# Attention gate rows of the first two groups of heads made earlier in a block, with a second buffer for them

## The chip, the core and the metric

The kernel runs on one core of a Trainium2 chip. The metric is the device time of one execution in microseconds (us). Three runs of the kernel before took 712.25, 712.70 and 713.23 us; the median is 712.7 us. The profile is that of one more execution, which took 712.6 us; its span, from the first to the last instruction, is 710.8 us.

## The reference, cut to what matters

One layer of attention without softmax over 2048 tokens of width 128 (16 heads of 8 columns), and then a mixture of experts (8 experts, 2 for each token, and a shared one). The part that matters here is the gate of the queries:

```python
q = _l2norm(split_heads(x_norm @ Wq)); k = _l2norm(split_heads(x_norm @ Wk)); v = split_heads(x @ Wv)
resonance = jax.nn.sigmoid((jnp.einsum('bhtd,bhsd->bhts', q, k) - THRESH) * SHARP)
gate_q = jnp.einsum('bhtd,d->bht', q, gq)
gate_k = jnp.einsum('bhsd,d->bhs', k, gk)
modulation = resonance * gate_q[..., :, None] * gate_k[..., None, :]
collapse = jnp.einsum('bhts,bhsd->bhtd', modulation, v)
# ... collapse @ Wo + bo, layer norm, residual; then for each token
out = out + comb[:, e:e + 1] * _swiglu(xn, gate_up_w[e], down_w[e])   # e = 0..7, two of them not zero
out = out + _swiglu(xn, shared_gate_up_w, shared_down_w)
```

Since `gate_q` does not depend on the key, the kernel multiplies the sum over the keys by it at the end, once per head and query.

## The kernel before, in words

The 2048 queries are cut into 4 blocks of 512 (index `i`). A block has 64 rounds (index `k`): 4 groups of 4 heads, and 16 tiles of 128 keys for each group. A round has three steps. TensorE makes the scores of 4 heads into two pairs of PSUM banks (three pairs are used in turn). ScalarE makes two sigmoids of 128x1024 from them. TensorE multiplies the sigmoids by the values and adds them up in the PSUM bank `AV`. In the order of TensorE's program, a round holds the scores of round `k` and the values of round `k - 1`.

At the end of a group, VectorE multiplies `AV` by the gate rows of the group and writes the product to `coll` (`collapse`, L1259 to L1267; in VectorE's order it stands in the first round of the next group). The gate rows are made by two matmuls from the queries of the group, `qT[:, g]`, into the PSUM bank `GB` (`gate_rows`, L887 to L894); VectorE copies them from there to the tile `gate_q` (`gates`, L1546 to L1550). The list `GATE_ROUNDS` says in which round of a block this is done for each of the four groups: 15, 31, 47 and 60. There is one tile `gate_q`, so the copy of a group waits for the product of the group before.

While the attention of block `i` runs, the experts' work for block `i - 1`, already through attention, is done in the same rounds, in an order written out by hand. For `i` from 1 to 3:

- Round 1: the last part of the output projection; VectorE then does bias, layer norms and residual (`attention_out`).
- Rounds 8 and 9: the normed tokens are turned, and the router's logits are made. In round 9 VectorE picks the two experts (`choose`, ending with `mask`) and scales the rows for the experts (`rows_scaled`, two operations of 128x512, L1321 and L1322).
- Round 11: TensorE counts the tokens of each expert with the mask (`rank`, L940 and L942). VectorE works out the place of each row (`places`, L1360 to L1375; after L1366 the bank is free) and splits the rows into high and low halves (`rows_split`, L1327 and L1329). GpSimd then scatters the rows to DRAM by these places, in eight indirect DMAs (L631), and SyncE loads them back as tiles of one expert each.
- Rounds 23 to 60: the parts of the experts' units, three per unit: the gate matmuls, the turn of a tile with the down matmuls of an earlier unit, and the up matmuls. VectorE clips the gate (L1384), multiplies (L1391), copies turned tiles (L1411), writes the down result (L1422) and splits the hidden rows (L1401 a cast to the high half, L1403 the low half). GpSimd makes the product of the two factors (L657) and ScalarE the second sigmoid (L728).
- The ten parts of a block's units that don't fit before round 60 are carried to the next block's rounds 5 and 13 to 20 (`CARRIED`). So block 1 has none of them, and blocks 2 and 3 have them. The shared expert is done in rounds 21 and 22.

All of this, the gate rows, the projection, the routing, the rank and the experts' parts, shares the one bank `GB` until the tail. The function that uses it next on TensorE is handed a list `readers`, the semaphores that say that VectorE has read what was in the bank, and waits for them first. After `gate_rows` that is `gateb_copied`; after `route` it is `diff_ready`; after `rank` it is `place_ready`. Each engine runs its instructions in order; in one round of VectorE's program the routing steps and parts come first, then `collapse`, then `gates`.

Block 0 has no experts' work: in its rounds VectorE finds the largest weights (from round 17), makes scales and splits the weights (from round 33). Its first eight rounds lie inside the prologue that makes queries, keys and values. Behind the last block stands a tail with the rest of the experts.

Of the kernel before, what the change touches and what calls it, by code (L numbers as in the profile page):

```python
# [21 lines left out]
P = 128  # L22
# [6 lines left out]
NG = H // G  # L29
TB = 512  # L30
SUB = TB // P
NB = T // TB
ST = T // P
# [12 lines left out]
QK_SCALE = 64.0  # L46
# [8 lines left out]
ALU = mybir.AluOpType  # L55
# [20 lines left out]
OUT_ROUND, TURN_ROUND, ROUTE_ROUND, RANK_ROUND = 1, 8, 9, 11  # L76
FINISH_ROUNDS = (38, 41, 44, 50, 53, 56, 59)
FIRST_PART, LAST_PART = 23, 60
# [1 line left out]
SPLIT_SHARED_ROUND = 14  # L80
SHARED_PARTS = {0: 21, 1: 21, 2: 22}
PROJECT_ROUND = LAST_PART + 1
GATE_ROUNDS = (ST - 1, 2 * ST - 1, 3 * ST - 1, LAST_PART)


MAX_ROUND, BOUND_ROUND, SCALE_ROUND, SPLIT_ROUND = 17, 26, 29, 33
# [34 lines left out]
def build(nc, x, wqkv, vecs, consts, ident16, wo, router, gu, down, out):  # L121
    ctx = ExitStack()
    with ctx:
        def sb(name, shape, dt=F32):
            return ctx.enter_context(nc.sbuf_tensor(name, shape, dt))

        def sem(name):
            return ctx.enter_context(nc.semaphore(name))
# [9 lines left out]
        vg = sb("vg", [P, ST, H, HD])  # L138
        qT = sb("qT", [P, NG, TB], F16)
        coll = sb("coll", [P, NG, TB])  # L140
        gate_q = sb("gate_q", [P, TB])
        gq_parts = sb("gq_parts", [P, 8])
        gq16 = sb("gq16", [P, 3], BF16)
        gm_a = sb("gm_a", [P, P], BF16)
# [108 lines left out]
        AV = ctx.enter_context(nc.psum_tensor("AV", [P, TB], F32))  # L253
        GB = ctx.enter_context(nc.psum_tensor("GB", [P, TB], F32))
# [64 lines left out]
        gateb_copied = sem("gateb_copied")  # L319
        coll_ready = sem("coll_ready")  # L320
# [139 lines left out]
        def wait(eng, s, value):  # L460

            if not isinstance(value, int) or value > 0:
                eng.wait_ge(s, value)
# [338 lines left out]
        def _(pe):  # L802
# [84 lines left out]
            def gate_rows(i, g, readers):  # L887

                free(readers)
                if i == 0 and g == 0:  # L890

                    pe.wait_ge(setup, 7)
                nc.tensor.matmul(GB[:], gm_a[:], qT[:, g, :], start=True, stop=False)
                nc.tensor.matmul(GB[:], gm_b[:], qT[:, g, :], start=False, stop=True).then_inc(gateb_mm, 1)  # L894
# [130 lines left out]
            def unit_part(i, u, part, readers):  # L1025

                if part == 0:
                    return gate(i, u, readers)
                if part == 2:
                    return up(i, u, readers)  # L1030
                read = []
                if u > LAG:
                    read += hidden_out(i, u - LAG, readers)
                if turned_with(u):
                    read += turn_tiles(i, u, [] if u > LAG else readers)
                return read

            def rounds(i, experts, first=0):

                readers = [(gateb_copied, i * NG)] if experts else [(qk_copied, 4 * NB)]  # L1040
                for k in range(first, ROUNDS):
# [26 lines left out]
                    for j, u, part in parts[1:]:  # L1068
                        readers = unit_part(j, u, part, readers)
                    if k in GATE_ROUNDS:  # L1070
                        g = GATE_ROUNDS.index(k)
                        gate_rows(i, g, readers)
# [63 lines left out]
        def _(dve):  # L1136
            v = nc.vector
# [122 lines left out]
            def collapse(i, g):  # L1260

                dve.wait_ge(av_mm, i * ROUNDS + (g + 1) * ST)
                dve.wait_ge(gateb_copied, i * NG + g + 1)
                if g == 0:

                    wait(dve, proj_mm, i)
                v.tensor_tensor(coll[:, g, :], AV[:], gate_q[:], ALU.mult).then_inc(coll_ready, 1)  # L1267

            def attention_out(i, link):

# [275 lines left out]
            def gates(i, g):  # L1546

                dve.wait_ge(gateb_mm, i * NG + g + 1)
                wait(dve, coll_ready, i * NG + g)
                v.tensor_scalar(gate_q[:], GB[:], 1.0 / QK_SCALE, None, ALU.mult).then_inc(gateb_copied, 1)  # L1550

            def rounds(i, experts):
                for k in range(ROUNDS):
# [25 lines left out]
                    if k % ST == 0 and k > 0:  # L1579
                        collapse(i, k // ST - 1)  # L1580
                    elif k == 0 and i > 0:
                        collapse(i - 1, NG - 1)
                    if k in GATE_ROUNDS:
                        gates(i, GATE_ROUNDS.index(k))
                    if i > 1 and k in FINISH_ROUNDS:
# [3 lines left out]
            for i in range(1, NB):  # L1589
                rounds(i, True)  # L1590
            collapse(NB - 1, NG - 1)
            attention_out(NB, link)
            expert_in(NB)
# [68 lines left out]
```

## Time and profile before

| what | value |
|---|---|
| median of three runs | 712.7 us |
| the profiled execution / its span | 712.6 us / 710.8 us |
| TensorE busy (matmuls) | 610.6 us, 86% of the span |
| ScalarE busy | 565.1 us, 80% |
| VectorE busy | 412.7 us, 58% |
| GpSimd busy | 164.6 us, 23% |
| the sigmoids of the scores, on ScalarE | 512, mean 1065 to 1068 ns |
| the copy of the gate rows, L1550 on VectorE | 16, mean 690 ns |
| mean granted clock of TensorE | 0.953 of full speed |

In rows of the trace, PE is TensorE, PEld its loads of weights, DVE is VectorE, ACT is ScalarE and POOL is GpSimd. Times are microseconds from the start of the span. A sigmoid of 128x1024 lasts about a microsecond by its row, but the next one starts before it ends. Values of 4 heads stand as one row of eight matmuls. Blocks 0 to 3 begin to make scores at about 37 (inside the prologue), 181, 317 and 457 us; the tail begins at about 600 us.

### The profile page before, as it was taken

To read this page: it belongs to the slowest core of one execution; us is meant where nothing else is said; L and a number is where in the kernel's file an instruction comes from. 1 tells how busy PE (TensorE), PEld (TensorE's weight loads), DVE (VectorE), ACT (ScalarE), POOL (GpSimd) and SP (SyncE) were. 2 spreads that over 40 slices of the span, in tenths; PEclk is the share of its full clock that TensorE was granted. 3 is DMA by queue.
4 is the path that set the end of the run, shared out by engine and by line. 5 is a ranking of instruction groups with operands and counts; after the bars stand their busy time and mean duration, and the time that the engine had idled before them with its cause. 6 is when DMAs were issued, how large, how long until landed. Compare 5 with 4: busy or idle time off the path is not lost.

```text
span 710.8 us, 15316 instructions
## 1 busy us (share of the span) xinstructions
PE 610.6 (86%) x5928; PEld 256.5 (36%) x5928; DVE 412.7 (58%) x1105; ACT 565.1 (80%) x663; POOL 164.6 (23%) x149
## 2 busy tenths in 40 slices
PE   3587999999999999999999999999999997159830
PEld 2453211112222344442333444423334443148830
DVE  6876184930552555427735566376455564768984
ACT  1578899999999999989989999899899995015520
POOL 1123000000022221200514311006143210063862
PEclk9889999999999999999999999999999999568985
DMA  8600001630024344430344544204434442059711
GB/s 322 245 30 31 30 9 19 256 122 1 9 91 136 120 143 118 139 94 1 124 131 134 156 126 141 92 1 138 141 116 137 143 124 75 0 181 371 272 46 48
DMA packets 47639, 82.02 MB, mean 115 GB/s; under 512 B 5456, under 2 KB 25168, under 8 KB 47568
## 3 DMA queue, kind: packets, MB, share of 16 engines
q1 hardware_dynamic: 45088, 76.31, 32.7%
q0 software_dynamic: 2048, 4.20, 2.1%
q8 instruction: 47, 0.77, 0.4%
q10 hardware_dynamic: 432, 0.54, 0.3%
q14 instruction: 24, 0.20, 0.1%
HBM read 64.59 MB, written 16.45 MB: 114 GB/s over the span
## 4 chain that ended last, share of the span: by engine, by line
PE 72%; DVE 12%; issue 6%; POOL 4%; ACT 4%; DMA 2%; POOLq 0%; DVEq 0%
PE AV L883 37%; PE GB L957 14%; PE S L869 7%; PE UO L869 3%; PE GB L904 2%; ACT res L753 2%; POOL work L657 2%; DVE gate_q L1550 1%; DVE coll L1267 1%; DVE work L1391 1%; PE GB L952 1%; PE UO L849 1%; POOL xs_dram L631 1%; POOL res L645 1%; PE GB L829 1%
## 5 line engine op out<-in xcount | busy, mean ns | idle before, releaser
L753 ACT ACTIVATE res<-S 128x1024 f32<-128x1024 f32 x348 | 349.1, 1065 | 23.1 <-PE S L869 11.2
L883 PE MATMUL AV<-res,vg 128*8 128x512 f32 x2048 | 304.2, 595 | 1.8 <-DVE coll L1267 1.8
L753 ACT ACTIVATE res<-UO 128x1024 f32<-128x1024 f32 x164 | 175.1, 1068 | 8.3 <-PE S L869 6.7
L657 POOL TENSOR_TENSOR work<-work 128x512 f32<-128x512 f32 x64 | 81.5, 1275 | 280.2 <-DVE work L1391 278.7
L869 PE MATMUL S<-qT,kT 32*128 32x512 f16 x696 | 104.0, 387 | 2.7 <-ACT res L753 2.2
L1384 DVE TENSOR_SCALAR work<-GB,scl 128x512 f32<-128x512 f32 x55 | 44.5, 809 | 63.2 <-PE GB L957 62.3
L957 PE MATMUL GB<-xT,gu_ring 128*128 128x128 f16 x1044 | 74.0, 221 | 6.0 <-DVE gate_q L1550 2.3
L869 PEld LDWEIGHTS S<-qT,kT 32*128 32x128 f16 x696 | 25.8, 91 | 144.0 <-ACT res L753 91.9
L728 ACT ACTIVATE work<-work,scl 128x512 f32<-128x512 f32 x64 | 46.8, 732 | 37.3 <-DVE work L1384 30.2
L631 POOL DMA_INDIRECT xs_dram<-xrow,slot x32 | 32.4, 1013 | 188.7 <-issue 145.6
L957 PEld LDWEIGHTS GB<-xT,gu_ring 128*128 128x128 f16 x1044 | 59.1, 98 | 25.8 <-issue 17.4
L869 PE MATMUL UO<-qT,kT 32*128 32x512 f16 x328 | 63.6, 384 | 0.0
L883 PEld LDWEIGHTS AV<-res,vg 128*8 128x8 f32 x2048 | 36.7, 87 | 72.6 <-ACT res L753 30.3
L1403 DVE TENSOR_TENSOR hid_lo<-work,hid_hi 128x512 f16<-128x512 f32 x64 | 49.4, 772 | 3.3 <-ACT hid_hi L743 1.8
L1391 DVE SCALAR_TENSOR_TENSOR work<-work,scl,GB 128x512 f32<-128x512 f32 x45 | 33.6, 746 | 27.5 <-PE GB L957 27.3
L1550 DVE TENSOR_SCALAR gate_q<-GB 128x512 f32<-128x512 f32 x16 | 11.0, 690 | 51.6 <-PE GB L894 51.6
L869 PEld LDWEIGHTS UO<-qT,kT 32*128 32x128 f16 x328 | 15.4, 90 | 67.3 <-ACT res L753 45.7
L957 PE MATMUL GB<-dn_ring,hid_hi 128*128 128x128 f16 x320 | 31.4, 220 | 3.0 <-issue 1.6
L1267 DVE TENSOR_TENSOR coll<-AV,gate_q 128x512 f32<-128x512 f32 x16 | 11.0, 690 | 36.5 <-PE AV L883 36.5
L1411 DVE COPY xT<-GB 128x256 f16<-128x256 f16 x45 | 12.8, 291 | 32.9 <-PE GB L952 30.1
L957 PE MATMUL GB<-dn_ring,hid_lo 128*128 128x128 f16 x160 | 28.9, 219 | 0.0
L957 PEld LDWEIGHTS GB<-dn_ring,hid_hi 128*128 128x128 f16 x320 | 23.0, 98 | 13.7 <-issue 11.5
(254 smaller groups left out, 689.9 us busy)
## 6 DMA issues: line engine op xcount, KB each, us to landing
gu_ring<-gu_dram SPq DMA_DIRECT2D x48, 512.0 KB, 3.4
dn_ring<-dn_dram SPq DMA_DIRECT2D x52, 256.0 KB, 2.9
work<-in_gu SPq DMA_DIRECT2D x8, 512.0 KB, 10.6
gu_dram<-gu_ring SPq DMA_DIRECT2D x8, 512.0 KB, 2.6
kT<-gu_dram SPq DMA_DIRECT2D x8, 512.0 KB, 6.2
ys_dram<-work SPq DMA_DIRECT2D x45, 64.0 KB, 2.7
work<-in_down SPq DMA_DIRECT2D x8, 256.0 KB, 11.0
dn_dram<-dn_ring SPq DMA_DIRECT2D x8, 256.0 KB, 2.9
```

The lines of the kernel that those rows point to most:

```text
L631: nc.gpsimd.indirect_dma_start(xs_dram, bass.IndirectOffsetOnAxis(ap=slot[:, i % 2, n:n + 1], axis=0), xrow[:, n % SUB, :], None).then_inc ...
L657: nc.gpsimd.tensor_tensor(hid[u % 2], prod[u % 2], sg[u % 2], ALU.mult).then_inc(hid_ready, 1)
L728: nc.scalar.activation(sg[c % 2], gate_c[c % 2], ACT.Sigmoid, scale=scale(S_SIG)).then_inc(sg_ready, 1)
L753: nc.scalar.activation(res[:, k % 2, 2 * half:2 * half + 2, :].rearrange("p h t -> p (h t)"), score_banks(i, k, half).rearrange("p h t -> ...
L869: mm = nc.tensor.matmul(banks[:, j % 2, :], kT[r, g, s * P:(s + 1) * P], qT[r, g, :], start=True, stop=True)
L883: mm = nc.tensor.matmul(AV[32 * j:32 * j + HD, :], vg[:, s, G * g + j, :], res[:, k % 2, j, :], start=s == 0, stop=s == ST - 1)
L957: mm = nc.tensor.matmul(bank, w, v, start=first and n == 0, stop=last and n == 2)
L1267: v.tensor_tensor(coll[:, g, :], AV[:], gate_q[:], ALU.mult).then_inc(coll_ready, 1)
L1384: v.tensor_scalar(gate_c[u % 2], gate_bank(i, u), scale(S_HI), scale(S_LO), ALU.min, ALU.max).then_inc(gate_clipped, 1)
L1391: v.scalar_tensor_tensor(out=prod[u % 2], in0=gate_c[u % 2], scalar=scale(S_PROD), in1=up_bank(i, u), op0=ALU.mult, op1=ALU.mult).then_inc ...
L1403: v.tensor_tensor(hid_lo[:, n % LAG], hid[u % 2], hid_hi[:, n % LAG], ALU.subtract).then_inc(hid_split, 1)
L1550: v.tensor_scalar(gate_q[:], GB[:], 1.0 / QK_SCALE, None, ALU.mult).then_inc(gateb_copied, 1)
```

## The change

The tile `gate_q` gets two buffers, used by groups 0 and 2 and by groups 1 and 3. The copy of a group therefore waits for the product of two groups before. And the gate rows of group 0 and group 1 are made in rounds 10 and 12 of the block, instead of 15 and 31. Groups 2 and 3 keep rounds 47 and 60. Both hold for all four blocks.

```diff
-GATE_ROUNDS = (ST - 1, 2 * ST - 1, 3 * ST - 1, LAST_PART)
+GATE_ROUNDS = (RANK_ROUND - 1, RANK_ROUND + 1, 3 * ST - 1, LAST_PART)
...
-        gate_q = sb("gate_q", [P, TB])
+        gate_q = sb("gate_q", [P, 2, TB])
...
-                v.tensor_tensor(coll[:, g, :], AV[:], gate_q[:], ALU.mult).then_inc(coll_ready, 1)
+                v.tensor_tensor(coll[:, g, :], AV[:], gate_q[:, g % 2], ALU.mult).then_inc(coll_ready, 1)
...
                 dve.wait_ge(gateb_mm, i * NG + g + 1)
-                wait(dve, coll_ready, i * NG + g)
-                v.tensor_scalar(gate_q[:], GB[:], 1.0 / QK_SCALE, None, ALU.mult).then_inc(gateb_copied, 1)
+                wait(dve, coll_ready, max(i * NG + g - 1, 0))
+                v.tensor_scalar(gate_q[:, g % 2], GB[:], 1.0 / QK_SCALE, None, ALU.mult).then_inc(gateb_copied, 1)
```

`ST` is 16 and `RANK_ROUND` is 11. On TensorE the two gate matmuls stand at the end of their round, behind the values; in round 10 the bank's last user is `route`, in round 11 `rank` comes after them, and in round 12 the second two matmuls come after `rank`. In blocks 2 and 3 the next user after these is the carried part of round 13.

## Rows read from the trace of the kernel before

**Rows 1.** The page, its parts 1 and 4: busy us (share) xcount; chain by engine.

```profile
PE 610.6 (86%) x5928; PEld 256.5 (36%) x5928; DVE 412.7 (58%) x1105; ACT 565.1 (80%) x663; POOL 164.6 (23%) x149
...
PE 72%; DVE 12%; issue 6%; POOL 4%; ACT 4%; DMA 2%; POOLq 0%; DVEq 0%
```

**Rows 2.** Windows: stretch, length, busy us per engine, granted clock, DMA share, GB/s.

```profile
335.00:364.00 29.00, 27.48 (x292) 10.54 (x291) 18.89 (x58) 25.96 (x31) 10.77 (x10) 1.00 0.40 120
```

**Rows 3.** Timeline, block 1, rounds 31 and 32: start, us, engine, line, operation [idle before <-releaser].

```profile
243.86 0.75 DVE L1391 SCALAR_TENSOR_TENSOR work<-work,scl,GB 128x512 f32<-128x512 f32 x1 [0.94 <-PE GB L957]
...
244.73 0.39 PE L893 MATMUL GB<-qT,gm_a 128*128 128x512 f16 x1
...
245.27 0.39 PE L869 MATMUL S<-qT,kT 32*128 32x512 f16 x4
245.37 0.69 DVE L1550 TENSOR_SCALAR gate_q<-GB 128x512 f32<-128x512 f32 x1 [0.76 <-PE GB L894]
245.70 1.94 ACT L753 ACTIVATE res<-S 128x1024 f32<-128x1024 f32 x2 [1.26 <-PE S L869]
...
246.12 0.84 PE L957 MATMUL GB<-xT,gu_ring 128*128 128x128 f16 x12 [0.46 <-DVE gate_q L1550]
```

**Rows 4.** Timeline of ScalarE, block 1, first activations of rounds 12 and 16.

```profile
204.74 1.05 ACT L753 ACTIVATE res<-UO 128x1024 f32<-128x1024 f32 x1
...
212.36 1.02 ACT L753 ACTIVATE res<-S 128x1024 f32<-128x1024 f32 x1 [0.15 <-PE UO L869]
```

**Rows 5.** Timeline of ScalarE, block 0: rounds 10 and 11, 13, and 16.

```profile
80.65 1.94 ACT L753 ACTIVATE res<-S 128x1024 f32<-128x1024 f32 x2
...
85.17 1.08 ACT L753 ACTIVATE res<-UO 128x1024 f32<-128x1024 f32 x1
...
90.98 1.02 ACT L753 ACTIVATE res<-UO 128x1024 f32<-128x1024 f32 x1 [0.15 <-PE S L869]
```

**Rows 6.** Chain that ended last, block 0, rounds 16 and 32: start, us, what.

```profile
90.95 1.02 PE AV L883 x8
...
120.54 1.02 PE AV L883 x8
```

**Rows 7.** Timeline of VectorE, block 2, rounds 9 to 15.

```profile
336.13 0.17 DVE L1341 TENSOR_TENSOR tdiff<-top 128x4 f32<-128x4 f32 x1
...
338.38 0.69 DVE L1322 TENSOR_TENSOR work<-work,grow 128x512 f32<-128x512 f32 x1
339.10 0.19 DVE L1360 TENSOR_TENSOR full<-GB,const_sb 128x32 f32<-128x32 f32 x1
...
340.27 0.19 DVE L1366 SCALAR_TENSOR_TENSOR place<-starts,GB 128x32 f32<-128x32 f32 x1
...
342.85 0.81 DVE L1384 TENSOR_SCALAR work<-GB,scl 128x512 f32<-128x512 f32 x1
...
347.26 0.74 DVE L1391 SCALAR_TENSOR_TENSOR work<-work,scl,GB 128x512 f32<-128x512 f32 x1
```

**Rows 8.** Timeline of TensorE, block 2: rank, scores of 12, parts of 13 and 16.

```profile
338.20 0.40 PE L940 MATMUL GB<-mask,id 128*128 128x8 f16 x10
...
339.75 0.39 PE L869 MATMUL S<-qT,kT 32*128 32x512 f16 x2
...
341.92 0.84 PE L957 MATMUL GB<-xT,gu_ring 128*128 128x128 f16 x12
...
349.45 0.84 PE L957 MATMUL GB<-xT,gu_ring 128*128 128x128 f16 x12 [0.46 <-DVE gate_q L1550]
```

**Rows 9.** Timelines of GpSimd and VectorE, block 2: products, VectorE beside them.

```profile
328.36 1.28 POOL L657 TENSOR_TENSOR work<-work 128x512 f32<-128x512 f32 x1 [22.86 <-DVE work L1391]
328.39 1.27 DVE L427 TENSOR_SCALAR small<-small 128x4 int32<-128x4 int32 x1
329.70 0.17 DVE L428 TENSOR_SCALAR small<-small 128x4 int32<-128x4 int32 x1
...
355.33 1.27 POOL L657 TENSOR_TENSOR work<-work 128x512 f32<-128x512 f32 x1
...
356.84 0.42 DVE L1401 CAST hid_hi<-work 128x512 f16<-128x512 f32 x1
```

## The prediction

> **What bounds the kernel now.** I read the page first: TensorE is busy for 86% of the span and ScalarE for 80%, and TensorE carries 72% of the chain that ended last [rows 1]. The windows give full granted clock through the middle of the run, also where TensorE stands still for parts of a microsecond [rows 2], so a stall there costs its own length and no clock. Then I read timelines, since 16 small steps are moved. Two regimes show. In block 0, and in rounds 4 to 20 of block 1, ScalarE sets the pace: two activations of 0.917 us per round, 1.833 us, with TensorE waiting. Where expert parts run (rounds 21 to 63, and from 13 on in blocks 2 and 3), TensorE's stream of scores, one expert part and values sets it; ScalarE waits [rows 3].
>
> What the moved step costs today: the two matmuls push the next scores back 0.54 us (244.73 to 245.27). In a round with an expert part the next part must then wait for VectorE to read the shared bank GB: the copy runs 245.37 to 246.06 and the part starts at 246.12 [rows 3]. Without the step, scores would start at 244.73 and the part 0.33 us later, at 245.06 (VectorE's read for the part before ended at 244.61 [rows 3]). Cost: 1.06 us. I followed ScalarE through the next three rounds with that shift: its 1.26 us of idle time [rows 3] shrinks to 0.72 and no values wait for it, so the 1.06 us arrives in full. In the ScalarE regime the cost is smaller: the activations that should be four rounds apart (4 x 1.833 = 7.33) are 212.36 - 204.74 = 7.62 apart across round 15 of block 1, 0.29 us [rows 4]; in block 0 it is 90.98 - 85.17 - 5.50 = 0.31 us [rows 5], and 120.54 - 90.95 = 29.59 against 16 x 1.833 = 29.33 gives 0.26 us for a whole group with its gate step [rows 6].
>
> **What is removed.** Round 31: 1.06 us in each of blocks 1, 2, 3 (the same pattern stands in all three), 0.26 in block 0. Round 15: 0.29 in block 1, 0.31 in block 0; in blocks 2 and 3 it is part of the count below. The second buffer itself removes no wait that binds: the copy follows the earlier product by several rounds on the same engine.
>
> **What is added, blocks 2 and 3.** I write block 2's times; block 3 repeats them about 140.66 us later. The copy of round 10 stands on VectorE behind the routing and the row scaling. The latter ends at 338.38 + 0.69 = 339.07 [rows 7].
> - Round 10: TensorE's gate matmuls need only the logits read (difference done at 336.30 [rows 7]); they run 337.67 to 338.21, no wait.
> - Round 11: the rank matmuls use GB, so they now wait for the copy: 339.10 + 0.69 + 0.05 = 339.84, where they stood at 338.20 [rows 7, 8]. A wait of 1.30 us (scores(11) would leave TensorE at 338.54). Behind the rank stand values(10) and scores(12) on TensorE, and the whole of the placing on VectorE.
> - Scores(12) follow after 0.43 of rank and 0.98 of values: 341.25 against 339.75 [rows 8], +1.50. ScalarE idles about 1.2 us.
> - Round 12: values(11) now find their inputs ready (0.97 instead of 1.51 us), end at 342.55; placing reads GB from 340.38 and frees it 1.36 later (its first and sixth steps, 339.10 and 340.27 + 0.19 [rows 7]), at 341.74, so the second gate matmuls do not wait: 342.55 to 343.09. Scores(13) end their issue at 343.42.
> - Round 13: the carried expert part needs GB, but the copy stands behind placing and the row split, a stretch of 342.85 - 339.10 = 3.75 us [rows 7]: it starts at 340.38 + 3.75 = 344.13 and ends at 344.82. The part starts at 344.87 instead of 341.92 [rows 8]: a stall of 1.45, lateness +2.95.
> - Rounds 13 to 16: in the old order part 16 starts 349.45 - 341.92 = 7.53 us after part 13 [rows 8]; that holds round 15's gate step and its wait. In the new order the steps sum to 6.22: part and values 1.75, scores and part of round 14 1.09, values 0.98, scores and part of round 15 1.10, values 0.97, scores 0.33 us. VectorE's late clip product moves from 347.26 [rows 7] to 350.20 and ends at 350.95, just in time. Part 16 starts at 351.09: +1.64.
> - Round 19: GpSimd's queue. Its scatters start with the row split, 1.2 us late, and its product waits for the clip product at 350.95, so the second four scatters end late and the next product starts at about 357.63 (5.15 us after 352.48) instead of 355.33, and ends at 358.90. VectorE's cast to the high half, before at 356.84, stood clear of it [rows 9]; moved by 1.64 it would be due at 358.47, inside the product. When this happened elsewhere, an operation that takes 0.17 took 1.27 us and ended with GpSimd's product [rows 9]. If the cast is held so, it starts at 358.90, +0.43, and the down matmuls of round 20, which wait for its result, pass that on. Bounds: 0 (not held) and 1.27 - 0.17 = 1.10 (held for a whole product). I take 0.43, from where the two would stand.
>
> By the Trainium skill (SBUF — State Buffer, section "Who interferes with whom") a VectorE cast between SBUF tiles in a two-port mode and a GpSimd instruction exclude each other, and the one that starts first keeps the port to its end. The row of 1.27 us agrees; whether this cast is such an operation no row shows. By that rule the total is the one below; with the cast free it is 0.86 less.
>
> So blocks 2 and 3 each: +1.64 + 0.43 - 1.06 = +1.01 us.
>
> **Blocks 1 and 0.** Block 1 has no carried parts. Its rank waits as in block 2 (the same offsets 135.70 us earlier), so scores(12) come at 205.55 and the first activation of round 12 at 205.98 against 204.74 [rows 4]: +1.24. From there ScalarE is the pace again and the second gate step hides: values(11) found their inputs ready, and TensorE is back in time. Minus 0.29, minus 1.06: -0.11. Block 0 has no routing. Round 10: scores(11) come 0.54 later, and the first activation at 81.76 instead of 80.65 + 0.91 = 81.56 [rows 5]. Round 12 pushes scores(13) to 85.26, the activation to 85.69 against 85.17 [rows 5]: +0.52. Minus 0.31 and 0.26: -0.05.
>
> **Nothing else moves.** Scatter and tile loads come about 1.3 us later in block 1, 2.3 in blocks 2 and 3, while the tiles' first use is 0.95 and 2.07 later; the loads had over a microsecond in hand, so I take nothing for that. SP stages the next block's rows after the group's last scores, as before, and its weight loads run rounds ahead. Past the middle, the lateness carries to the end one for one.
>
> **Sum.** -0.05 - 0.11 + 2 x 1.01 = +1.86 us on the profiled execution's 712.6 us (span 710.8 and 1.8 around it): 714.5. The median of the runs shown is 712.7, 0.1 from that, and I leave the figure.
>
> **The rivals.**
> 1. Cast not held: the two stalls and the gains alone, 1.86 - 0.86 = +1.0, 713.6. For it: in none of this cast's places in the trace is it long, but it never meets the product there. Against it: the row of 1.27 us.
> 2. Faster: the lateness of blocks 2 and 3 is taken up by round 21. Rounds 17 to 20 hold waits of the down matmuls on VectorE; should these be waits for something that did not move, +2.07 vanishes and the gains of round 31 stand: -0.05 - 0.11 - 2.12 = -2.3, 710.3. It decides on when part 16 starts: with +0.2 or less instead of +1.64 it comes true. Against it: they follow values and copies of the same chain, which move along. A half way house, with the copy at round 13 not in the way, is 2 x 1.45 less than forecast: 711.6.
> 3. Late tiles: the scatter's lateness passes the microsecond in hand, so the first tiles of blocks 2 and 3 are turned late, up to 0.7 us each: 715.9.
> 4. The change does not do what it says, the copies cost as much in one round as in the other: 712.6.
>
> **Chances and range.** Forecast 0.46, rival 1 0.27, rival 2 with its half way house 0.12, rival 3 0.09, rival 4 0.06. What a measurement of this kernel can tell from no change is about 0.2%, 1.4 us: 711.3 to 714.1. The forecast lies 0.4 us beyond, rival 1 0.5 inside, so each gives some of its chance to the other side, about evenly: slower 0.51, same 0.36, faster 0.13. The forecast's own range is 713.8 to 715.3. The range for 8 in 10 reaches over rivals 1, 3 and 4: 711.4 to 716.0.
>
> **What would show it.** In the changed profile, blocks 1 to 3: a wait of about 1.3 us of the rank matmuls on the gate copy; in blocks 2 and 3 a wait of about 1.45 us of round 13's expert part on it; no such wait left at rounds 16 and 32, and 1.06 us less between parts 31 and 32; the cast of round 19 at about 0.85 us or the product clear of it; block 0 unchanged within 0.1 us. The prediction is wrong if the rank does not wait, if round 13's part starts within 0.3 us of its scores, or if part 16 is less than 1 us late.

## The result, and the profile after

In the timing that compares the two, the changed kernel took 715.25 us (median of 20 runs, 713.71 to 717.58) and the kernel before 713.63 us (20 runs, 712.25 to 715.32). The ratio is 1.0025, with a 95% interval of 1.0016 to 1.0034: slower by 1.1 to 2.4 us. The forecast was +1.86 us, which is 714.5 us counted from the profiled execution's 712.6. Over 20 runs the kernel before takes 0.9 us more than the median of three that the forecast had, so the difference of the two kernels is the number to compare, not the time.

The profiled execution of the changed kernel took 716.03 us, its span is 714.2. These are the lines that answer to those of [rows 1]:

```profile
PE 608.3 (85%) x5928; PEld 255.5 (36%) x5928; DVE 413.5 (58%) x1105; ACT 564.9 (79%) x663; POOL 164.2 (23%) x149
...
PE 71%; DVE 13%; issue 6%; POOL 4%; ACT 4%; DMA 2%; POOLq 0%; DVEq 0%
```

The work is the same, and a little more of the chain stands on VectorE. The two spans differ by 3.4 us, twice what the timing says. To see why, I took one mark per group of heads in both traces, the start of VectorE's product (`collapse`), and counted each from VectorE's last copy of turned keys, the last step of the prologue. That copy itself is 2.06 us later in the changed kernel's trace. Over all ten kernels of this study, with the same code up to there, it moves between -0.27 and +2.25 us, so it is not the change. Counted from it, the marks show what the change did:

| kernel | prologue's end | block 0, last product | block 1, first / second | block 2, first / second | block 3, first / last | ratio of the timing, 95% interval |
|---|---|---|---|---|---|---|
| changed | +2.06 | -0.05 | +1.15 / -0.14 | +1.85 / +1.05 | +2.62 / +1.56 | 1.0025, 1.0016 to 1.0034 |
| e1 two buffers only | +2.25 | +0.01 | +0.01 / 0.00 | 0.00 / 0.00 | +0.01 / +0.01 | 1.0005, 0.9993 to 1.0017 |
| e2 first move only | +0.69 | -0.05 | +1.14 / +0.92 | +0.89 / +1.43 | +1.32 / +2.12 | 1.0027, 1.0016 to 1.0038 |
| e3 second move in blocks 0, 1 | +1.84 | -0.05 | +1.15 / -0.14 | -0.16 / +0.39 | +0.30 / +1.12 | 1.0018, 1.0002 to 1.0034 |
| e4 copies first | -0.27 | -0.05 | +0.38 / -0.27 | +0.29 / +0.05 | +0.89 / +0.65 | 1.0006, 0.9994 to 1.0019 |
| e5 = e2, GpSimd's order | +1.99 | -0.04 | +1.15 / +0.92 | +0.88 / +0.88 | +0.77 / +0.77 | 1.0001, 0.9989 to 1.0012 |
| e6 = changed, GpSimd's order | +0.81 | -0.05 | +1.15 / -0.14 | +1.83 / +0.76 | +2.34 / +1.27 | 1.0006, 0.9995 to 1.0017 |
| e7 = e3 and e4, GpSimd's order | +0.78 | -0.05 | +0.39 / -0.35 | -0.70 / -0.69 | -0.74 / -0.75 | 0.9997, 0.9985 to 1.0009 |
| e8 = e7, late row split | -0.25 | -0.05 | +0.38 / -0.35 | -1.15 / -1.16 | -1.69 / -1.70 | 0.9973, 0.9962 to 0.9984 |
| e9 late split and order, no move | +1.25 | 0.00 | -0.01 / -0.01 | +0.10 / +0.10 | +0.27 / +0.26 | 1.0000, 0.9987 to 1.0013 |

All but the ratios in microseconds against the kernel before, each from one profile, to 0.01 us. A step between two columns is what a stretch lost or gained: "first" products stand in round 16 of a block, "second" in round 32.

Blocks 2 and 3 lose at the moved copies. Timeline of TensorE, changed kernel, block 2: rank, round 13's part, part 16 (before: [rows 8]; this block starts 1.92 us late as a whole):

```profile
341.77 0.41 PE L940 MATMUL GB<-mask,id 128*128 128x8 f16 x10 [1.25 <-DVE gate_q L1550]
...
346.80 0.84 PE L957 MATMUL GB<-xT,gu_ring 128*128 128x128 f16 x12 [1.38 <-DVE gate_q L1550]
...
353.36 0.84 PE L957 MATMUL GB<-xT,gu_ring 128*128 128x128 f16 x12 [0.25 <-DVE work L1391]
```

The two idle times with their releaser, the gate copy, are the two new waits. VectorE's side, same block (before: [rows 7]):

```profile
340.30 0.69 DVE L1322 TENSOR_TENSOR work<-work,grow 128x512 f32<-128x512 f32 x1
341.03 0.69 DVE L1550 TENSOR_SCALAR gate_q<-GB 128x512 f32<-128x512 f32 x1
...
346.06 0.68 DVE L1550 TENSOR_SCALAR gate_q<-GB 128x512 f32<-128x512 f32 x1
...
350.03 0.62 DVE L1401 CAST hid_hi<-work 128x512 f16<-128x512 f32 x1
...
352.56 0.74 DVE L1391 SCALAR_TENSOR_TENSOR work<-work,scl,GB 128x512 f32<-128x512 f32 x1
...
360.75 0.68 DVE L1401 CAST hid_hi<-work 128x512 f16<-128x512 f32 x1
```

Each copy follows at once on what stands ahead of it in VectorE's queue: the first on the row scaling, the second on the row split. Neither waits for TensorE.

And round 31 gains. Changed kernel, block 1, rounds 31 and 32 (before: [rows 3]):

```profile
246.84 0.75 DVE L1391 SCALAR_TENSOR_TENSOR work<-work,scl,GB 128x512 f32<-128x512 f32 x1 [0.94 <-PE GB L957]
...
247.71 0.39 PE L869 MATMUL S<-qT,kT 32*128 32x512 f16 x4
248.04 0.84 PE L957 MATMUL GB<-xT,gu_ring 128*128 128x128 f16 x12
248.14 1.94 ACT L753 ACTIVATE res<-S 128x1024 f32<-128x1024 f32 x2 [0.73 <-PE S L869]
```

The part now starts 1.20 us after the product of round 31 (246.84 to 248.04); it was 2.26 (243.86 to 246.12). That is the 1.06 us, and ScalarE's idle time fell from 1.26 to 0.73.

### The profile page after: what moved, and what is told of

The parts are those of the page before. It is cut to its first block, busy times and chain, and to the rows that moved or that the text cites. A ratio compares the mean times of both kernels' runs of the same rounds, so it can differ in the third digit from the quotient of the medians.

```text
span 714.2 us, 15312 instructions
## 1 busy us (share of the span) xinstructions
PE 608.3 (85%) x5928; PEld 255.5 (36%) x5928; DVE 413.5 (58%) x1105; ACT 564.9 (79%) x663; POOL 164.2 (23%) x149
## 4 chain that ended last, share of the span: by engine, by line
PE 71%; DVE 13%; issue 6%; POOL 4%; ACT 4%; DMA 2%; POOLq 0%; DVEq 0%
PE AV L883 36%; PE GB L957 14%; PE S L869 7%; PE UO L869 3%; PE GB L904 2%; ACT res L753 2%; POOL work L657 2%; DVE gate_q L1550 1%; DVE coll L1267 1%; DVE work L1391 1%; PE GB L952 1%; POOL xs_dram L631 1%; POOL res L645 1%; PE UO L849 1%; PE GB L829 1%
```

## The experiments

### e1: the second buffer alone

```diff
-GATE_ROUNDS = (RANK_ROUND - 1, RANK_ROUND + 1, 3 * ST - 1, LAST_PART)
+GATE_ROUNDS = (ST - 1, 2 * ST - 1, 3 * ST - 1, LAST_PART)
```

> Only the second buffer; the rows are made in rounds 15, 31, 47, 60 as before. My theory: the buffer removes no wait that binds, so the time is that of the kernel before within 0.1% (712.0 to 713.9), and every group's product stands at the same distance from the block before. Rival (the second buffer itself costs or gives something): over 0.7 us either way.

Measured: 714.27 us, ratio 1.0005 (0.9993 to 1.0017). Every mark stands within 0.02 us of the kernel before. The marks show no effect of the buffer alone. They also show how exactly two traces agree where nothing differs, so that a tenth of a microsecond in the table can be read.

### e2: the first move alone

```diff
-GATE_ROUNDS = (RANK_ROUND - 1, RANK_ROUND + 1, 3 * ST - 1, LAST_PART)
+GATE_ROUNDS = (RANK_ROUND - 1, 2 * ST - 1, 3 * ST - 1, LAST_PART)
```

> Two buffers, rounds 10, 31, 47, 60: the first move alone. My theory: the rank matmuls wait 1.3 us for the copy in blocks 1 to 3, but in blocks 2 and 3 round 13's part has no copy to wait for, and losing round 15's step pays: at the first product of the block +0.95 us in block 1, -0.4 in blocks 2 and 3, -0.1 in block 0; nothing more at round 32. Sum +0.1 us, same as before. Rival (the wait of the rank is the main loss): blocks 2 and 3 are late by over 1 us each at their first product and the sum is +2 us or more.

Measured: 716.25 us, ratio 1.0027; +2.12 at the last product. Both theories failed, the rival in its mechanism: its sum came true. Block 1 lost 1.19 us up to its first product and 0.97 up to its second, about as expected (0.95), but blocks 2 and 3 were not late at their first product (0.89 - 0.92 and 1.32 - 1.43: -0.03 and -0.11). They lost +0.54 and +0.80 after it, before the second, where nothing had been moved. The traces of GpSimd and VectorE in round 19 show what stands there. Block 2, then block 3, GpSimd:

```profile
357.78 1.30 POOL L657 TENSOR_TENSOR work<-work 128x512 f32<-128x512 f32 x1
...
499.16 1.29 POOL L657 TENSOR_TENSOR work<-work 128x512 f32<-128x512 f32 x1
```

and VectorE:

```profile
358.42 0.95 DVE L1401 CAST hid_hi<-work 128x512 f16<-128x512 f32 x1
...
499.51 1.23 DVE L1401 CAST hid_hi<-work 128x512 f16<-128x512 f32 x1
```

The cast, 0.42 us by itself [rows 9], starts inside GpSimd's product and ends 0.3 us after it: 0.53 and 0.81 us longer, the loss to within 0.01. Below, this is called the hold; e5 tests it.

### e3: the second move in blocks 0 and 1 only

```diff
+def gate_at(i):
+    return GATE_ROUNDS if i < 2 else (RANK_ROUND - 1, 2 * ST - 1, 3 * ST - 1, LAST_PART)
...
-                    if k in GATE_ROUNDS:
+                    if k in gate_at(i):
```

> As the changed kernel in blocks 0 and 1 (rounds 10 and 12), but in blocks 2 and 3 the second rows stay in round 31. My theory (the stall of round 13's carried part on the second copy is what makes the change lose): blocks 0 and 1 as changed, -0.05 and -0.1 us; blocks 2 and 3 -0.4 each; sum -0.9 us, 0.1% faster than before and 0.4% faster than the changed kernel. Rival (the loss is the late rank and the late scatter): no better than the changed kernel, +1.6 us against before.

Measured: 714.66 us, ratio 1.0018; +1.12 at the last product, where I had expected -0.9, and less than the rival's +1.6. Without the second copy in round 12 the first products of blocks 2 and 3 are no longer late (-0.02 and -0.09 against +1.99 and +1.57 in the changed kernel, each against the mark before). But round 31 gives nothing back, and the hold after the first product takes 0.55 and 0.82. The second move thus costs block 2 0.66 us net (1.19 against 0.53) and gains block 3 0.22 (0.51 against 0.73): its stall pushes the cast out from under GpSimd's product.

### e4: VectorE's copies first

```diff
                             choose(i, link)
+                            gates(i, 0)
                             rows_scaled(i, link)
                         if k == RANK_ROUND:
                             places(i, link)
+                            gates(i, 1)
                             rows_split(i)
...
-                    if k in GATE_ROUNDS:
+                    if k in GATE_ROUNDS and not (experts and k < ST):
                         gates(i, GATE_ROUNDS.index(k))
```

> The changed kernel with VectorE's two copies moved ahead in its order, in blocks 1 to 3: the first between routing and row scaling, the second between placing and row split. My theory: the rank's wait falls from 1.3 to 0.5 us and round 13's from 1.4 to 1.15; part 16 of blocks 2 and 3 is 0.6 us late instead of 1.6 to 2.0, block 1 gains 0.8 instead of 0.1; but GpSimd's scatter comes no earlier, so the cast of round 19 may be held up to 1 us: sum between -1.7 and +0.3 us against before. Rival (it is TensorE's extra gate step and not VectorE's order that costs): like the changed kernel, +1.6 us.

Measured: 714.01 us, ratio 1.0006; +0.65 at the last product. TensorE of e4, block 2:

```profile
338.51 0.41 PE L940 MATMUL GB<-mask,id 128*128 128x8 f16 x10 [0.46 <-DVE gate_q L1550]
...
343.24 0.84 PE L957 MATMUL GB<-xT,gu_ring 128*128 128x128 f16 x12 [1.08 <-DVE gate_q L1550]
```

The rank's wait fell from 1.25 to 0.46 us and round 13's from 1.38 to 1.08. Block 1 gained (-0.22 instead of -0.09 between its start and its second product), and block 2 lost 0.56 us up to its first product instead of 1.99. So VectorE's order made up most of the loss up to that product. Behind it the cast took 1.23 and 1.24 us in blocks 2 and 3, 0.82 more than its own time.

### e5 and e6: GpSimd's order

```diff
                     scatter(i, (0, 1, 2, 3))
                     product(i - 1, NU - 2)
-                    scatter(i, (4, 5, 6, 7))
+                    scatter(i, (4, 5))
                     product(i - 1, NU - 1)
+                    scatter(i, (6, 7))
```

e5 is e2 with this edit, e6 the changed kernel with it.

> As the first move alone (rounds 10 and 31), but in blocks 2 and 3 GpSimd makes the carried product before its last two scatters, so that it is done before the cast of round 19. My theory (that product holds the cast, 0.95 and 1.23 us where 0.42 is its own time): the cast is back at 0.42 us, and the 0.5 and 0.8 us that blocks 2 and 3 lost between their first and second product of a group are gone; sum from the last step of the prologue +0.8 us instead of +2.1. Rival (the loss in rounds 17 to 31 comes from elsewhere, the cast only looks long): +2 us as it was.

Measured: 713.82 us, ratio 1.0001; +0.77. GpSimd and VectorE of e5 in round 19 of block 2 (the cast is L1402 here):

```profile
358.19 1.26 POOL L657 TENSOR_TENSOR work<-work 128x512 f32<-128x512 f32 x1 [1.40 <-DVE work L1392]
```

```profile
359.71 0.42 DVE L1402 CAST hid_hi<-work 128x512 f16<-128x512 f32 x1
```

The product ends before the cast starts, the cast is back at 0.42, and blocks 2 and 3 lose nothing between first and second product (0.88 / 0.88, 0.77 / 0.77). The rival is out: the hold was the loss.

> The changed kernel with the same order of GpSimd's work. My theory: there the hold was 0.26 us in block 2 and none in block 3, so 0.3 us less at most: +1.2 us from the last step of the prologue instead of +1.5; the stalls of rounds 11 and 13 stay at 1.25 and 1.38 us. Rival (GpSimd's order was most of the loss): +0.3 us or less.

Measured: 713.57 us, ratio 1.0006; +1.27 at the last product, 0.29 less than the changed kernel, all of it in block 2. By the marks it is as expected: in the changed kernel the hold is the small part, the two stalls the large one. The timing is less clear. Its interval, 0.9995 to 1.0017, is -0.4 to +1.2 us, which leaves the rival's +0.3 open and ends just below the mark's +1.27. In this profile the stretch after the last product is 0.79 us shorter than in the kernel before, against 0.18 in the changed kernel; whether GpSimd's order does something there is not shown.

### e7 and e8: a version that could win

e7 joins e3, e4's early copies and GpSimd's order. e8 also moves the row split in blocks 2 and 3:

```diff
                             places(i, link)
-                            if i < 2:
-                                gates(i, 1)
-                            rows_split(i)
+                            if i < 2:
+                                gates(i, 1)
+                                rows_split(i)
...
                             unit_part(j, u, part)
+                        if k == RANK_ROUND + 2 and i > 1:
+                            rows_split(i)
```

> Second rows in round 12 in blocks 0 and 1 only, in round 31 in blocks 2 and 3; VectorE's copies first; GpSimd's order as in the two others. My theory: block 0 -0.05, block 1 -0.25, blocks 2 and 3 -0.3 each with no hold: -0.9 us against before. Rival (in blocks 2 and 3 the first move costs as much as it gives, with the hold gone too): -0.3 us or more.

Measured: 712.93 us, ratio 0.9997 (0.9985 to 1.0009); -0.75 at the last product (-0.9 expected): block 3 gave 0.05 instead of 0.3, and why is not shown. By the timing it can't be told from the kernel before.

> As the one before, and in blocks 2 and 3 VectorE's row split stands behind the clip of round 13's part instead of ahead of it. My theory (in these rounds TensorE waits for VectorE's queue, 3.75 us of placing and row split ahead of the clip): the clip comes about a microsecond earlier and part 16 starts 1.1 us before its old place: -1.1 in each of blocks 2 and 3, -2.5 us in all against before, 0.35% faster. Rival (TensorE's own work bounds rounds 13 to 16): no better than the one before it, -0.9 us.

Measured: 711.29 us, ratio 0.9973 (0.9962 to 0.9984); -1.70 at the last product. It beats both kernels, by 0.27% and, through their ratios to the kernel before, by about 0.5%. The gain is smaller than expected (blocks 2 and 3 -0.80 and -0.53 at their first product, not -1.1). In block 2 of e7, round 13's part and VectorE's clip of it, which stands behind the row split:

```profile
342.72 0.84 PE L963 MATMUL GB<-xT,gu_ring 128*128 128x128 f16 x12
```

```profile
344.52 0.80 DVE L1390 TENSOR_SCALAR work<-GB,scl 128x512 f32<-128x512 f32 x1
```

The clip comes 1.80 us after the part's start. TensorE of e8, block 2: the rank waits 0.46 us, and round 13's part, as in e7, does not wait:

```profile
338.47 0.41 PE L946 MATMUL GB<-mask,id 128*128 128x8 f16 x10 [0.46 <-DVE gate_q L1556]
...
341.71 0.84 PE L963 MATMUL GB<-xT,gu_ring 128*128 128x128 f16 x12
```

and VectorE clips that part 0.88 us after its start, 0.92 earlier than in e7, and splits the rows behind it:

```profile
342.59 0.81 DVE L1390 TENSOR_SCALAR work<-GB,scl 128x512 f32<-128x512 f32 x1
343.32 0.41 DVE L1333 CAST xrow<-work 128x512 f16<-128x512 f32 x1
```

### e9: the same order without the earlier rows

The kernel before with GpSimd's order and the late row split.

> The kernel before, gate rows in rounds 15 and 31, with only GpSimd's order and the late row split of the kernel run last. It tells whether that kernel's gain comes from the earlier rows at all. My theory: rounds 13 to 16 lose a little waiting for VectorE in the kernel before (0.2 to 0.4 us), and round 15's gate step stays, so -0.3 us in each of blocks 2 and 3, nothing in blocks 0 and 1: -0.6 us by the last product against -1.7 of the kernel run last. Rival (the order of VectorE's queue is all, the earlier rows give nothing): -1.3 us or more.

Measured: 713.82 us, ratio 1.0000 (0.9987 to 1.0013); +0.26 at the last product, not -0.6. My theory of that run was wrong in its size and sign, and so is its rival: the late split gives nothing where round 15 still holds a gate step. In block 2 that step now waits for the clip product, which stands behind the late row split:

```profile
349.41 0.39 PE L894 MATMUL GB<-qT,gm_a 128*128 128x512 f16 x1 [0.25 <-DVE work L1392]
```

So e8's gain needs the earlier rows and the reordered queues together. Which of its reorderings it could do without was not tried.

## Why the prediction was right, step by step

- **Block 0** (-0.05): measured -0.05, but by two errors that cancel: +0.43 at the first product where +0.21 was forecast (0.52 - 0.31), and -0.48 behind it instead of -0.26. The pace under these terms was read too long. From the start at 80.65 to that at 85.17 [rows 5] five activations are made in 4.52 us, 0.904 each and not 0.917. A round is then 1.81 us, and the gate step costs 0.39 us in block 1 and in round 15 of block 0, not 0.29 and 0.31, and 0.66 over the next group, not 0.26.
- **The rank's wait** (1.30 us): 1.25 in blocks 2 and 3, 1.23 in block 1. **Round 13's stall** (1.45): 1.38 in blocks 2 and 3. In both the copy stands where VectorE's queue put it, as worked out.
- **Block 1** (-0.11): -0.09, from -0.05 to -0.14. At the first product it is +1.20, not +0.95; e2, with round 31 unchanged, shows 0.22 of that going away by itself before the second.
- **Round 31** (1.06): the changed kernel's -0.14 against e2's +0.92 at block 1's second product is 1.06.
- **Part 16 of blocks 2 and 3** (+1.64): in block 2, 353.36 against 349.45 [rows 8] is 3.91, less the 1.92 that the block had before: +1.99; in block 3 +1.57 at the first product. Block 2's excess of 0.35 comes after part 13, which started as late as forecast (346.80 - 341.92 - 1.92 = 2.96 against 2.95). It stands on VectorE in round 14: a cast took 0.62 us there (0.42 by itself) while GpSimd was issuing scatters, the two instructions behind it were slow too, and the clip product came at 352.56, so part 16 waited 0.25. The prediction took collisions with GpSimd's products into account and none with its scatters. The traces speak for the scatters (see the last section), but no experiment moved them to test it.
- **The cast of round 19** (+0.43 each): 0.68 us instead of 0.42 in block 2, +0.26; none in block 3, where it started 0.09 us before the product ended. Of the sum, this is the term that was sized worst: 0.26 us for both blocks where 0.86 was forecast, nearer to rival 1 (no hold) than to the forecast. e2, e4 and e5 show that the mechanism is right and can cost up to 0.82 us per block. The Trainium skill (SBUF — State Buffer, section "Who interferes with whom") says that a cast in a two-port mode and a GpSimd instruction exclude each other; the trace agrees for this cast, which ended 0.3 us behind GpSimd's product when it started inside it (e2) and took 0.42 when it did not (e5).
- **The other rivals.** The lateness was not taken up by round 21 (rival 2): part 16 came +1.99 and +1.57 late, and between the first and second products block 2 changed by -0.80, which is the hold less round 31's gain (0.26 - 1.06), block 3 by -1.06. Nor is there room in these for a wait for late tiles (rival 3).
- **The sum** (+1.86): +1.56 at the last product of the profile, and 1.0025 x 713.63 - 713.63 = 1.8 us by the timing. Blocks 2 and 3 came to +1.19 and +0.51 where +1.01 each was forecast: part 16 was forecast 0.35 too low in block 2 and 0.07 too high in block 3, the hold 0.17 and 0.43 too high. The mechanism is the one forecast; that the timing comes within 0.1 us of the sum is partly luck, as its own interval is 1.1 to 2.4. The gain and the loss of the second move nearly cancel: 1.06 us back in round 31 for the stall of round 13.

What stays open is the tail after the last product, where the prediction took the lateness to carry through one for one. Its length differs by up to 1.15 us in single profiles (changed kernel -0.18, e2 -1.15, e6 -0.79, e7 +0.83 against the kernel before), and one profile of each can't tell chance from slack there. It goes along with TensorE's mean granted clock in the tail, though not strictly: 0.77 of full speed in e2 and 0.78 in e6, 0.76 in the kernel before, 0.75 in e7.

## What to carry to other kernels

A moved step must be costed in every in-order queue that it joins: here the two matmuls of a gate step take TensorE 0.54 us, but the copy that frees the bank stood on VectorE behind 1.4 us of row scaling and 3.75 us of placing and row split, and the next users of the shared bank waited 1.25 and 1.38 us for them. Lateness on one engine also slides other engines' work into each other, so look for pairs that were clear of each other by chance. And when a move gains in one place and loses in another, try reordering the queue it loses in: with the second rows of blocks 2 and 3 left in round 31, and the copies, the row split and the GpSimd product in another order, the kernel is 0.27% faster instead of 0.25% slower.

## What the runs showed of the hardware that was not expected

**A cast beside GpSimd.** A cast of 128x512 from 32 to 16 bits on VectorE took 0.41 to 0.43 us in all 430 places of the eleven traces where GpSimd was idle, and up to 1.24 us where it started inside a GpSimd product. Beside one of GpSimd's indirect DMAs it depends on when it starts. Block 2, GpSimd and then VectorE, in the kernel before:

```profile
344.99 0.96 POOL L631 DMA_INDIRECT xs_dram<-xrow,slot  x1 [0.30 <-issue]
```

```profile
345.14 0.42 DVE L1401 CAST hid_hi<-work 128x512 f16<-128x512 f32 x1
```

and in the changed kernel (the first cast, 350.03, is shown above with 0.62 us):

```profile
349.47 0.96 POOL L631 DMA_INDIRECT xs_dram<-xrow,slot  x1 [0.30 <-issue]
350.73 0.96 POOL L631 DMA_INDIRECT xs_dram<-xrow,slot  x1 [0.30 <-issue]
```

```profile
350.69 0.77 DVE L1403 TENSOR_TENSOR hid_lo<-work,hid_hi 128x512 f16<-128x512 f32 x1
351.38 0.54 DVE L1314 CAST xn_hi<-work 128x512 f16<-128x512 f32 x1
```

Of 153 such casts that overlap one indirect DMA and nothing else on GpSimd, the 141 that start before it or up to 0.51 us into it took 0.41 to 0.48 us. The 12 that start 0.54 us into it or later all ended 0.22 or 0.23 us after its end, whenever they began, and the longest took 0.65. That is a pattern of the traces; no run was made to test it.

**The prologue.** The kernel before took 712.3 to 715.3 us over its 20 runs, and the prologue, the same code in all kernels, moves by 2.5 us over the eleven profiles. Of the 2.06 us by which it is late in the profile of the changed kernel, 1.55 are there by one early step of VectorE, kernel before and then changed:

```profile
20.66 1.22 DVE L1219 TENSOR_REDUCE ssq<-pwork 128x128 f32<-128x1024 f32 x1 [1.90 <-ACT pwork L705]
```

```profile
22.21 1.22 DVE L1219 TENSOR_REDUCE ssq<-pwork 128x128 f32<-128x1024 f32 x1 [3.30 <-ACT pwork L705]
```

Just ahead of it the same matmuls took 0.62 us in the kernel before and 1.11 in the changed one:

```profile
16.55 0.62 PE L829 MATMUL GB<-w_qkv,lnb_all 128*128 128x272 f32 x2
```

```profile
17.36 1.11 PE L829 MATMUL GB<-w_qkv,lnb_all 128*128 128x272 f32 x2
```

That looks like the lower of TensorE's two clock levels, but the profile records no lower clock there, so the cause is not shown. The other half microsecond falls between 37 and 46 us, where the granted clock differs:

```profile
38.00:46.00 8.00, 6.38 (x40) 5.23 (x39) 4.79 (x8) 6.20 (x11) 3.30 (x4) 0.89 0.00 0
```

```profile
38.00:46.00 8.00, 7.26 (x29) 5.52 (x26) 5.25 (x10) 5.28 (x10) 3.30 (x4) 0.70 0.00 0
```

These are windows of the kernel before and of the changed one: stretch, length, busy time of TensorE, its weight loads, VectorE, ScalarE and GpSimd, granted clock, DMA share and GB/s. The lower means are parts of one stretch at the lower level (1.2 GHz, 0.50 of full speed), which is 10.2 us long in both but lies at 29.5 to 39.7 us in the kernel before and at 32.5 to 42.8 in the changed one.
